# First stage of a four-part gated block: context loads moved ahead, the bias row made by ScalarE, one more odd bias addition on GpSimd

## The chip, the cores and the metric

One Trainium2 chip; the same program runs on 8 cores. The metric is device time in microseconds of the slowest core; an execution's time lies a little above the span of its slowest core. A core has TensorE (PE in the profile: matrix products and transposes, results in PSUM banks `ps`), VectorE (DVE), ScalarE (ACT), GpSimd (POOL) and SyncE (SP), which here only issues DMAs. The engines run side by side and meet at semaphores.

## The reference

`x` and `ctx_1024` are 8 batches of 256 rows by 256 columns. Four gated parts follow one another:

```
x = x + tanh(g_xattn[0]) * L0_xattn(layernorm(x), ctx)      # the changed stage
x = x + tanh(g_ffn[0])   * L0_ffn(layernorm(x), w_gate, w_up, w_down)
x = x + tanh(g_xattn[1]) * L1_xattn(ctx, layernorm(x))
x = x + tanh(g_ffn[1])   * L1_ffn(layernorm(x))
# L0_xattn(x1, x2): x1 @ W1.T + (sum over rows of x2 @ W2.T) / 256 + b   -> one bias row per batch
# L0_ffn: x, up, gate and their products rounded to 16 bits with ONE scale over the whole tensor,
#         weights rounded to 4 bits in blocks of 32
```

The scale of `L0_ffn` is the largest absolute value over all 8 batches, so no product of that part can begin before the whole first part has been normalised. Each core computes the first two parts for all 8 batches (its own batch first) and the last two for its own.

## The kernel before, in words

Every engine has a program written out by hand; within an engine the order is that of the code, and only semaphores tie the engines together. The changed stage is the first part and the start of the second, about the first 48 us. `x` is 16 tiles of 128 rows; a batch `b` (0 to 7) is two tiles, a "chunk" `h` (0 to 3) is two batches, loaded by one DMA (`x_load(h)`). The context arrives transposed in two loads, `ctx_load(0)` for batches 0 to 3 and `ctx_load(1)` for 4 to 7. SyncE's queue holds, in this order: chunk 0, the first part's weight `w0`, chunk 1, chunk 2, context 0, chunk 3, context 1, then `w_gate` (`wg`); the later weights wait for `wg` to land.

For each chunk VectorE makes row statistics (`a_stats`, lines 562 to 574), GpSimd the inverse deviation (line 396) and x minus its mean (line 404). TensorE transposes a batch (`a_turn`, 1349), ScalarE copies the transpose out of PSUM (`x_turned`, 1076), TensorE multiplies it by the centred weight (`a_product`, 1379; that weight is finished by VectorE in line 590), and VectorE adds x back (`a_product_in`, 602). Line 1396 is a small product for the mean, line 1408 the bias rows of the 8 batches from the context's column sums, which ScalarE makes (`context_sum`, 1082). VectorE turns those rows into a centred high and low part (625 to 633); TensorE then copies each row over 128 partitions with 16 "selection" products (1418). Six batches get their bias row straight from PSUM on VectorE (`a_bias`, 643), two (1 and 3) on GpSimd (`add_bias`, 425) after a copy by ScalarE (`bias_out`, 1113). Row sums of squares come from ScalarE (`squares`, 1124), absolute row maxima from VectorE (`a_largest`, 650), the second inverse deviation from GpSimd in four groups (`rstd_of`, 431 and 396).

Beside this runs the rounding of `wg`: block scales on VectorE (`weight_scale`, 544 to 548), a multiplication in three pieces on GpSimd (417), rounding on ScalarE (`weight_round`, 1087), and back to values on VectorE in three pieces (`gate_weight_value`, 662). Line 682 joins maxima and deviations to the one number whose spread over the partitions (`largest`, 1454) gives the scale; the quantised x (694) and the first real product (1506) follow. The function `warm` (1356) issues products whose result nobody reads.

## Time and profile before

| | before |
|---|---|
| median of 3 runs | 228.02 us (227.08 to 228.68) |
| profiled execution | 228.42 us |
| span of its slowest core (core 0) | 226.3 us |
| spans of all cores | 222.5 to 226.3 us |
| TensorE busy on core 0 | 200.8 us, 89% |
| VectorE busy | 185.5 us, 82% |
| ScalarE busy | 140.1 us, 62% |
| GpSimd busy | 125.2 us, 55% |

The profiled execution took 228.42 us, 2.1 us above its longest span. Busy shares are means over very different stages; what the first 48 us hang on is read from the chain of waits and from the timelines, and the cores differ there, because their loads land at different times. Times in rows count from the core's own first instruction.

### The profile page before, as it was taken

To read this page: it belongs to the slowest core of one execution; us is meant where nothing else is said; L and a number is where in the kernel's file an instruction comes from. 1 tells how busy PE (TensorE), PEld (TensorE's weight loads), DVE (VectorE), ACT (ScalarE), POOL (GpSimd) and SP (SyncE) were. 2 spreads that over 40 slices of the span, in tenths; PEclk is the share of its full clock that TensorE was granted. 3 is DMA by queue.
4 is the path that set the end of the run, shared out by engine and by line. 5 is a ranking of instruction groups with operands and counts; after the bars stand their busy time and mean duration, and the time that the engine had idled before them with its cause. 6 is when DMAs were issued, how large, how long until landed. Compare 5 with 4: busy or idle time off the path is not lost.

```text
span 225.8 us, 3494 instructions; the slowest of 8 cores (222.5 to 226.3 us)
## 1 busy us (share of the span) xinstructions
PE 202.7 (90%) x1212; PEld 175.8 (78%) x1212; DVE 185.2 (82%) x400; ACT 140.0 (62%) x260; POOL 125.0 (55%) x137
## 2 busy tenths in 40 slices
PE   2789999989999999999999249998998989999993
PEld 2679869967788787888888149887897867899993
DVE  0378989999999757799999989868788679787765
ACT  2046858458668646999999599666253470076550
POOL 6136857600058002999995599372399634564551
PEclk9999997999999999999999956999999999999998
DMA  4797484000000003000005999000000500000001
GB/s 113 212 349 274 151 265 126 3 0 0 0 0 4 0 0 96 0 0 0 0 3 192 337 280 308 0 3 0 1 3 0 134 5 3 0 0 4 0 0 46
DMA packets 7248, 16.44 MB, mean 73 GB/s; under 512 B 2296, under 2 KB 4928, under 8 KB 6720
## 3 DMA queue, kind: packets, MB, share of 16 engines
q1 hardware_dynamic: 6384, 15.83, 22.1%
q10 hardware_dynamic: 848, 0.40, 0.7%
q8 instruction: 9, 0.15, 0.3%
q14 instruction: 7, 0.06, 0.1%
HBM read 15.18 MB, written 1.05 MB: 72 GB/s over the span
## 4 chain that ended last, share of the span: by engine, by line
PE 37%; DVE 35%; ACT 12%; DMA 7%; issue 6%; POOL 1%; DVEq 0%; SPq 0%; POOLq 0%
PE ps L1343 13%; DVE gbuf L777 5%; PE ps L1379 5%; DMA ubuf<-in_L_xattn_WT 4%; DVE amx L704 4%; ACT ps L1236 3%; DVE amx L760 3%; PE ps L1615 2%; DVE sigbuf L771 2%; DVE amc L650 2%; PE ps L1799 2%; PE ps L1804 2%; PE ps L1800 2%; ACT sigbuf L1208 2%; ACT gbuf L1212 2%
## 5 line engine op out<-in xcount | busy, mean ns | idle before, releaser
L1356 PE MATMUL ps<-ones,ident 128*128 128x128 f32 x268 | 41.8, 317 | 12.4 <-DVE amx L823 6.0
L1356 PEld LDWEIGHTS ps<-ones,ident 128*128 128x128 f32 x268 | 39.0, 227 | 14.2 <-DVE amx L823 6.5
L1343 PE MATMUL ps<-xqh,wTh 128*128 128x512 f32 x94 | 37.5, 399 | 0.0
L1343 PE MATMUL ps<-xql,wTh 128*128 128x512 f32 x94 | 36.7, 390 | 0.0
L1343 PE MATMUL ps<-xqh,wTl 128*128 128x512 f32 x94 | 36.6, 389 | 0.0
L453 POOL TENSOR_SCALAR gbuf<-gbuf,sg 128x512 f32<-128x512 f32 x20 | 23.4, 1196 | 16.2 <-DVE gbuf L782 16.2
L1343 PEld LDWEIGHTS ps<-xql,wTh 128*128 128x128 f32 x94 | 17.6, 188 | 3.7
L1343 PEld LDWEIGHTS ps<-xqh,wTl 128*128 128x128 f32 x94 | 17.7, 188 | 3.4
L1343 PEld LDWEIGHTS ps<-xqh,wTh 128*128 128x128 f32 x94 | 17.7, 188 | 3.4
L1145 ACT COPY gbuf<-ps 128x512 f32<-128x512 f32 x24 | 13.9, 589 | 8.9 <-PE ps L1343 8.9
L704 DVE TENSOR_REDUCE amx<-gbuf 128x1 f32<-128x512 f32 x24 | 15.2, 679 | 4.4 <-ACT gbuf L1145 4.4
L1060 DVE SCALAR_TENSOR_TENSOR ubuf<-ps,ubuf 128x256 f32<-128x256 f32 x32 | 13.6, 479 | 5.1 <-PE ps L1343 5.1
L526 POOL TENSOR_TENSOR hidl<-ubuf,hidh 128x256 fp32r<-128x256 f32 x16 | 11.8, 739 | 10.8 <-ACT ubuf L1331 10.8
L410 POOL TENSOR_TENSOR ubuf<-ubuf,wabs 128x1536 f32<-128x1536 f32 x1 | 4.1, 4070 | 21.3 <-ACT ubuf L1091 21.3
L460 POOL TENSOR_SCALAR ubuf<-ubuf,cup 128x1536 f32<-128x1536 f32 (+2 forms) x9 | 12.4, 1402 | 5.6 <-DVE cup L804 5.6
L1379 PE MATMUL ps<-gbuf,ubuf 128*128 128x256 f32 x64 | 14.9, 384 | 0.4 <-DVE gbuf L590 0.4
L777 DVE CUSTOM_DVE_ANT_0 gbuf<-gbuf,sigbuf 128x2048 f32<-128x2048 f32 x6 | 14.3, 2382 | 0.7 <-ACT gbuf L1212 0.7
L760 DVE TENSOR_REDUCE amx<-ubuf 128x1 f32<-128x1024 f32 x12 | 14.5, 1206 | 0.0
L823 DVE CUSTOM_DVE_ANT_0 ubuf<-ps,ubuf 128x1536 f32<-128x1536 int16 (+2 forms) x9 | 13.9, 1576 | 0.6 <-ACT ps L1236 0.6
L396 POOL TENSOR_TENSOR rs<-ve,neghalf 128x4 f32<-128x4 f32 (+2 forms) x8 | 8.6, 1069 | 9.6 <-DVE ve L574 9.3
L1236 ACT ACTIVATE ps<-gbuf,magic,cup 128x1536 f32<-128x1536 f32 (+1 forms) x8 | 12.6, 1580 | 1.8 <-DVE amx L823 1.0
L1379 PEld LDWEIGHTS ps<-gbuf,ubuf 128*128 128x128 f32 x64 | 11.8, 190 | 2.5 <-DVE gbuf L590 0.6
(342 smaller groups left out, 538.8 us busy)
## 6 DMA issues: line engine op xcount, KB each, us to landing
xwbuf<-in_L_ffn_ff_w SPq DMA_DIRECT2D x2, 2048.0 KB, 17.7
x<-in_x SPq DMA_DIRECT2D x4, 512.0 KB, 11.5
ubuf<-in_ctxT SPq DMA_DIRECT2D x2, 1024.0 KB, 14.6
xwbuf<-in_L_ffn_q_w SPq DMA_DIRECT2D x1, 1024.0 KB, 5.5
xwbuf<-in_L_ffn_o_w SPq DMA_DIRECT2D x1, 1024.0 KB, 8.0
gbuf<-in_L_ffn_w_gate SPq DMA_DIRECT2D x1, 768.0 KB, 16.6
ubuf<-in_L_ffn_w_up SPq DMA_DIRECT2D x1, 768.0 KB, 4.8
ubuf<-in_L_ffn_w_down SPq DMA_DIRECT2D x1, 768.0 KB, 6.5
```

What stands on the lines that cost most here:

```text
L453: nc.gpsimd.tensor_scalar(piece, piece, sg[:, 1:2], MAGIC, ALU.mult, ALU.add).then_inc(g_rnd, 1)
L460: nc.gpsimd.tensor_scalar(ubuf[:, first:last], ubuf[:, first:last], cup[:, 0:1], MAGIC, ALU.mult, ALU.add)\
L704: nc.vector.tensor_reduce(amx[:, n:n + 1], g[:, m, CH * j:CH * j + CH], AX.X, ALU.max, apply_absolute_value=True)\
L760: nc.vector.tensor_reduce(amx[:, 24 + n:25 + n], u[:, 2 * h:2 * h + 2, CH * j:CH * j + CH], AX.XY, ALU.max)\
L777: nc.vector.tensor_tensor_reduce(g[:, m, :], g[:, m, :], low16(sig[:, m % 2, :], U16), 1.0, 0.0, ALU.mult, ALU.max, amx[:, 40 + m:41 + m]) ...
L823: nc.vector.tensor_tensor_reduce(ubuf[:, first:last], low_half(product_rounded(n), I16), low_half(ubuf[:, first:last], I16), 1.0, 0.0, ALU ...
L1060: ins = nc.vector.scalar_tensor_tensor(acc[:, t, :], expert_out(e, t), nG[:, t, e:e + 1], acc[:, t, :], ALU.mult, ALU.add)
L1145: nc.scalar.copy(g[:, m, CH * j:CH * j + CH], bank(2 + n % 6)).then_inc(g_ev, 1)
L1236: nc.scalar.activation(product_rounded(n), gbuf[:, first:last], ACT.Identity, scale=cup[:, 1:2], bias=magic[:])\
L1343: ins = mm(out_, w[w_], v[v_], start=start and n == 0, stop=stop and n == 2, skip_group_check=True)
L1356: mm(ps[:, bank_, 0:P], ident[:], ones[:], start=True, stop=True, skip_group_check=True)
L1379: ins = mm(bank2(2 + b % 3)[:, t, :], xT[:, k, c0:c0 + P], w0s[:, k, :], start=(k == 0), stop=(k == KD - 1), skip_group_check=True)
```

## The change

SyncE's queue now holds chunk 0, `w0`, chunk 1, context 0, context 1, chunk 2, chunk 3, `wg`. TensorE does the products of batches 0 to 3, then ten `warm` products in five pairs that each wait for context sums, then the bias rows (with a third small product that adds the scaled bias `b0`), and only then all transposes and all products of batches 4 to 7. The second half of the context sums for batches 4 to 7 is one VectorE reduction, the rest stays on ScalarE. ScalarE instead of VectorE makes the scaled row, its mean and its high part; VectorE keeps the low part. ScalarE also subtracts the mean for x's last chunk. Batch 5's bias addition moves from VectorE to GpSimd. `weight_scale(0, wg)` moves on VectorE from behind `a_product_in(3)` to behind the second bias addition, and GpSimd's three multiplications of `wg` move behind its bias additions; `weight_round` moves behind the squares of batch 5. The second inverse deviations come in three groups. Three semaphores of later stages become one counter with the same waits.

```diff
             x_load(1)
+            ctx_load(0)
+            ctx_load(1)
             x_load(2)
-            ctx_load(0)
             x_load(3)
-            ctx_load(1)
...
                 pow_half(rs[:, q], ve[:, q], a_var, h + 1, a_rstd)
+                if h == 3:
+                    break
...
             add_bias(0)
             add_bias(1)
-            rstd_of(0, 3, 1, 3)
-            rstd_of(3, 5, 2, 5)
-            rstd_of(5, 7, 3, 7)
-            rstd_of(7, 8, 4, 8)
+            add_bias(2)
+            for h in range(3):
+                gate_weight_inverse(h)
+            rstd_of(0, 4, 1, 5)
+            rstd_of(4, 7, 2, 7)
+            rstd_of(7, 8, 3, 8)
...
             a_product_in(1)
-            a_stats(2)
             a_product_in(2)
-            a_stats(3)
-
...
             a_product_in(3)
-            dve.wait_ge(ld_wg, 16)
-            weight_scale(0, wg)
+            dve.wait_ge(ld_ctx[1], 16)
+            nc.vector.tensor_reduce(csum[:, 1, 4:NB], ctxT[:, 1, cols(4).start:].rearrange("p (b n) -> p b n", n=S), AX.X, ALU.add)\
+                .then_inc(a_csum1, 1)
+            a_stats(2)
+            a_stats(3)
+            dve.wait_ge(a_row, 4)
+            nc.vector.scalar_tensor_tensor(rbl[:], rbs, rbm[:, 3:4], rbh[:].bitcast(F32), ALU.add, ALU.subtract).then_inc(a_rb, 1)
             a_product_in(4)
             a_product_in(5)
...
-            for b in DIRECT:
-                a_bias(b)
+            a_bias(0)
+            a_bias(2)
+            dve.wait_ge(ld_wg, 16)
+            weight_scale(0, wg)
+            a_bias(4)
+            a_bias(6)
+            dve.wait_ge(a_rbB, 3)
+            a_bias(7)
...
-            a_largest(0)
-            a_largest(2)
-            a_largest(1)
+            for b in (1, 3, 0, 2, 4):
+                a_largest(b)
             gate_weight_value(0)
-            for b in (4, 3, 6, 5, 7):
+            for b in (5, 6, 7):
                 a_largest(b)
...
             for b in range(4):
                 x_turned(b)
+            nc.scalar.copy(selr[:], sel8[:]).then_inc(tanh_sel_ready, 1)
+            act.wait_ge(ld_b0, 16)
+            nc.scalar.activation(b0, b0, ACT.Copy, scale=float(S)).then_inc(tanh_sel_ready, 1)
+            nc.scalar.activation(rbm[:, 0:1], tg[0:NB, 0:1], ACT.Copy, scale=1.0 / S).then_inc(a_row, 1)
+            for b in range(NB):
+                context_sum(b)
             x_turned(4)
             x_turned(5)
...
+            act.wait_ge(a_first, 2)
+            act.wait_ge(a_row, 1)
+            nc.scalar.activation(rbs, ps[0:NB, 5, 0:D], ACT.Identity, scale=rbm[:, 0:1], bias=zero[0:NB], accum_out=rsum[:]).then_inc(a_row, 1)
...
+            nc.scalar.activation(rbh[:], rbs, ACT.Identity, bias=rbm[:, 3:4]).then_inc(a_row, 1)
...
             x_turned(6)
             x_turned(7)
...
+            act.wait_ge(a_var, 4)
+            for t in range(12, NT):
+                nc.scalar.activation(x[:, t, :], x[:, t, :], ACT.Identity, bias=negm[:, t:t + 1]).then_inc(a_xm3, 1)
...
-            for b in (0, 2, 1, 4, 3, 6, 5, 7):
+            for b in (1, 3, 0, 2, 4, 5):
                 squares(b)
+            weight_round(0, wg)
+            squares(6)
+            squares(7)
...
             a_product(1)
-            a_turn(4)
-            a_turn(5)
             a_product(2)
...
             a_product(3)
-            a_turn(6)
-            a_turn(7)
-            a_product(4)
-
-            a_product(5)
-            pe.wait_ge(a_csum, KD * NB)
+            for done in (2, 4, 6, 8, 10):
+                pe.wait_ge(a_csum, done)
+                warm(2, 7)
             pe.wait_ge(a_c0, 4)
...
+                mm(ps[0:NB, 5, 0:D], csum[:, k, :], w0[:, 2 + k, :], start=(k == 0), stop=False)
+            mm(ps[0:NB, 5, 0:D], ident[0:NB, 0:NB], b0, start=False, stop=True).then_inc(a_first, 1)
+            for b in (4, 5, 6, 7):
+                a_turn(b)
+            for b in (4, 5, 6, 7):
+                a_product(b)
```

TensorE's order from the finished weight to the first selection product, before (`gbuf` holds the weight, `ubuf` the transposed x and the context, `ident` the identity for transposes and for `warm`):

```order
4 L1379 MATMUL ps<-gbuf,ubuf 128x256 x8
5 L1349 MATMUL ps<-ident,x 128x128 x8
6 L1379 MATMUL ps<-gbuf,ubuf 128x256 x4
7 L1396 MATMUL ps<-w0bar,ubuf 128x2 x4
8 L1379 MATMUL ps<-gbuf,ubuf 128x256 x4
9 L1349 MATMUL ps<-ident,x 128x128 x8
10 L1379 MATMUL ps<-gbuf,ubuf 128x256 x8
11 L1408 MATMUL ps<-ubuf,csum 8x256 x2
12 L1379 MATMUL ps<-gbuf,ubuf 128x256 x8
13 L1418 MATMUL ps<-rbh,selr 128x256
```

and after the change:

```order
4 L1395 MATMUL ps<-gbuf,ubuf 128x256 x12
5 L1410 MATMUL ps<-w0bar,ubuf 128x2 x4
6 L1395 MATMUL ps<-gbuf,ubuf 128x256 x4
7 L1372 MATMUL ps<-ones,ident 128x128 x10
8 L1422 MATMUL ps<-ubuf,csum 8x256 x2
9 L1423 MATMUL ps<-gbuf,ident 8x256
10 L1365 MATMUL ps<-ident,x 128x128 x16
11 L1395 MATMUL ps<-gbuf,ubuf 128x256 x16
12 L1433 MATMUL ps<-rbh,selr 128x256
```

Ten `warm` products and one small product are new; the bias rows stand behind four batches' products instead of six, and four transposes and four products (16 instructions each) stand between them and the selection.

VectorE's order from the last `a_product_in` on, before:

```order
36 L602 SCALAR_TENSOR_TENSOR sigbuf<-ps,rs,x 128x256 x4
37 L643 TENSOR_TENSOR sigbuf<-sigbuf,ps 128x512 x6
38 L650 TENSOR_REDUCE amc<-sigbuf 128x2 x3
39 L662 SCALAR_TENSOR_TENSOR gbuf<-gbuf,wabs 128x512
40 L650 TENSOR_REDUCE amc<-sigbuf 128x2 x5
41 L662 SCALAR_TENSOR_TENSOR gbuf<-gbuf,wabs 128x512
42 L682 ISA amn,pmax<-amc,rs 128x16
```

and after:

```order
28 L611 SCALAR_TENSOR_TENSOR sigbuf<-ps,rs,x 128x256 x8
29 L642 TENSOR_TENSOR sigbuf<-sigbuf,ps 128x512 x2
30 L550 TENSOR_REDUCE wabs<-gbuf 128x48
31 L552 TENSOR_SCALAR wabs<-wabs 128x48
32 L554 RECIPROCAL winv<-wabs 128x48
33 L642 TENSOR_TENSOR sigbuf<-sigbuf,ps 128x512 x3
34 L649 TENSOR_REDUCE amc<-sigbuf 128x2 x5
35 L667 SCALAR_TENSOR_TENSOR gbuf<-gbuf,wabs 128x512
36 L649 TENSOR_REDUCE amc<-sigbuf 128x2 x3
37 L667 SCALAR_TENSOR_TENSOR gbuf<-gbuf,wabs 128x512
38 L686 ISA amn,pmax<-amc,rs 128x16
```

The three instructions of `weight_scale` (L550 to L554) came before the fifth `a_product_in` and now come between the bias additions, of which there are five.

GpSimd's order around its bias additions, before:

```order
27 L417 TENSOR_TENSOR gbuf<-gbuf,winv 128x512 x3
28 L425 TENSOR_TENSOR sigbuf<-sigbuf,gbuf 128x512 x2
29 L431 TENSOR_SCALAR ve<-ss 128x6
30 L396 TENSOR_TENSOR rs<-ve,neghalf 128x6
31 L431 TENSOR_SCALAR ve<-ss 128x4
```

and after:

```order
26 L429 TENSOR_TENSOR sigbuf<-sigbuf,gbuf 128x512 x3
27 L421 TENSOR_TENSOR gbuf<-gbuf,winv 128x512 x3
28 L435 TENSOR_SCALAR ve<-ss 128x8
29 L397 TENSOR_TENSOR rs<-ve,neghalf 128x8
30 L435 TENSOR_SCALAR ve<-ss 128x6
```

The three pieces of `wg` now follow three bias additions instead of preceding two.

## Rows read from the trace of the kernel before

**Rows 1.** Spans and clocks of the cores, cores 0 and 1.
```profile
core 0: 226.3 us, clock 0.976
core 1: 225.8 us, clock 0.967
```

**Rows 2.** Chain that ended last, core 1, 10 to 48 us: start, length, work.
```profile
14.02 0.91 DVE gbuf L590 x2
...
14.98 3.72 PE ps L1379 x16
18.70 0.87 PE ps L1349 x8
19.57 1.73 PE ps L1379 x8
21.30 0.79 PE ps L1396 x8
22.09 1.83 PE ps L1379 x8
...
28.71 1.03 PE ps L1408 x4
29.74 3.67 PE ps L1379 x16
```

**Rows 3.** Timeline of VectorE; first row core 1, then core 0: start, length, instruction.
```profile
43.88 0.17 DVE L682 CUSTOM_DVE_ANT_0 amn<-amc,rs 128x16 f32<-128x16 f32 x1
...
11.03 0.91 DVE L590 TENSOR_SCALAR gbuf<-gbuf,wbar,tg 128x256 f32<-128x256 f32 x2
...
44.03 0.17 DVE L682 CUSTOM_DVE_ANT_0 amn<-amc,rs 128x16 f32<-128x16 f32 x1
```

**Rows 4.** Timeline of core 1, VectorE, and the first selection product of TensorE.
```profile
25.62 1.74 DVE L544 TENSOR_REDUCE wabs<-gbuf 128x48 f32<-128x1536 f32 x1
...
27.99 1.56 DVE L602 SCALAR_TENSOR_TENSOR sigbuf<-ps,rs,x 128x256 f32<-128x256 f32 x4
...
33.32 0.38 PE L1418 MATMUL ps<-rbh,selr 8*128 8x256 f32 x1
...
34.22 3.67 DVE L643 TENSOR_TENSOR sigbuf<-sigbuf,ps 128x512 f32<-128x512 f32 x6
```

**Rows 5.** Timeline of GpSimd, core 1; the last row is core 0's.
```profile
28.15 3.06 POOL L417 TENSOR_TENSOR gbuf<-gbuf,winv 128x512 f32<-128x512 f32 x3 [0.62 <-DVE winv L548]
...
35.01 2.51 POOL L425 TENSOR_TENSOR sigbuf<-sigbuf,gbuf 128x512 f32<-128x512 f32 x2 [3.80 <-ACT gbuf L1113]
...
37.99 1.33 POOL L396 TENSOR_TENSOR rs<-ve,neghalf 128x6 f32<-128x6 f32 x1
...
43.02 0.70 POOL L396 TENSOR_TENSOR rs<-ve,neghalf 128x2 f32<-128x2 f32 x1
```

**Rows 6.** ScalarE: timeline of core 1, then line 1124 on core 0 (ns min/median/max).
```profile
31.25 1.58 ACT L1087 ACTIVATE gbuf<-gbuf,magic 128x1536 f32<-128x1536 f32 x1 [1.66 <-POOL gbuf L417]
...
L1124 ACT ACTIVATE gbuf<-sigbuf x16: 406/408/430, 35.3 to 41.3; 128x256 f32<-128x256 f32 x16
```

**Rows 7.** Timeline of core 0: first users of x's fourth chunk and the second context load.
```profile
20.33 1.41 DVE L566 BATCH_NORM_STATS2 st<-x 128x6 f32<-128x256 f32 x4 [0.92 <-DMA x<-in_x]
...
23.87 0.42 ACT L1082 ACTIVATE ubuf<-ubuf 128x256 f32<-128x256 f32 x1 [0.56 <-DMA ubuf<-in_ctxT]
```

**Rows 8.** Busy time by stretch, core 0, then core 1; the clock stands after POOL.
```profile
27.50:31.00 3.50, 3.50 (x9) 2.03 (x8) 3.40 (x10) 0.60 (x1) 2.74 (x3) 0.51 0.79 248
...
36.50:40.00 3.50, 3.50 (x20) 3.50 (x19) 3.50 (x7) 3.50 (x19) 3.07 (x5) 0.53 0.51 159
```

**Rows 9.** Timeline of TensorE, core 0.
```profile
27.22 1.60 PE L1408 MATMUL ps<-ubuf,csum 128*8 128x256 f32 x4 [1.96 <-ACT ubuf L1082]
...
44.59 0.83 PE L1356 MATMUL ps<-ones,ident 128*128 128x128 f32 x6
...
45.26 0.60 PE L1426 MATMUL ps<-ident,gbuf 128*128 128x128 f32 x4
```

More of the change, by code:

```diff
@@ L411, in weight_value, with gate_weight_inverse @@
                     .then_inc(w_deq, 1)
-            for h in range(3):
+            def gate_weight_inverse(h):
                 third = slice(WBLK // 3 * h, WBLK // 3 * (h + 1))
@@ L599, in a_product_in @@
                 dve.wait_ge(a_rstd, b // 2 + 1)
-                dve.wait_ge(a_xm, TB * b + TB)
+                if b < 6:
+                    dve.wait_ge(a_xm, TB * b + TB)
+                else:
+                    dve.wait_ge(a_xm3, TB * b + TB - 12)
                 for t in range(TB * b, TB * b + TB):
@@ L1080, in context_sum @@
                 act.wait_ge(ld_ctx[b // 4], 16)
-                for k in range(KD):
+                for k in range(KD if b < 4 else 1):
                     nc.scalar.activation(ctxT[:, k, cols(b)], ctxT[:, k, cols(b)], ACT.Copy, accum_out=csum[:, k, b:b + 1])\
@@ L1094, in _ @@
                 x_turned(b)
+            nc.scalar.copy(selr[:], sel8[:]).then_inc(tanh_sel_ready, 1)
[4 more added lines that the diff above has]
+                context_sum(b)
             x_turned(4)
             x_turned(5)
-            context_sum(0)
-            context_sum(1)
-            context_sum(2)
-            context_sum(3)
+            act.wait_ge(a_first, 2)
+            act.wait_ge(a_row, 1)
+            nc.scalar.activation(rbs, ps[0:NB, 5, 0:D], ACT.Identity, scale=rbm[:, 0:1], bias=zero[0:NB], accum_out=rsum[:]).then_inc(a_row, 1)
+            act.wait_ge(a_row, 2)
+            nc.scalar.activation(rbm[:, 3:4], rsum[:], ACT.Copy, scale=-1.0 / D).then_inc(a_row, 1)
+            act.wait_ge(a_row, 3)
+            nc.scalar.activation(rbh[:], rbs, ACT.Identity, bias=rbm[:, 3:4]).then_inc(a_row, 1)
+            nc.scalar.activation(rbm[:, 1:3], rsum[:].to_broadcast([NB, 2]), ACT.Copy, scale=1.0 / D).then_inc(a_row, 1)
             x_turned(6)
             x_turned(7)
-            context_sum(4)
-            context_sum(5)
-            context_sum(6)
-            context_sum(7)
-            nc.scalar.copy(selr[:], sel8[:]).then_inc(tanh_sel_ready, 1)
-            weight_round(0, wg)
+            act.wait_ge(a_var, 4)
+            for t in range(12, NT):
+                nc.scalar.activation(x[:, t, :], x[:, t, :], ACT.Identity, bias=negm[:, t:t + 1]).then_inc(a_xm3, 1)
             def bias_out(i):
@@ L1116, in _ @@
             bias_out(1)
+            bias_out(2)
             def squares(b):
@@ L1399, in _ @@
             a_product(3)
[L1400 to L1405 removed]
+            for done in (2, 4, 6, 8, 10):
+                pe.wait_ge(a_csum, done)
+                warm(2, 7)
             pe.wait_ge(a_c0, 4)
+            pe.wait_ge(a_csum, KD * NB - 4)
+            pe.wait_ge(a_csum1, 1)
+            pe.wait_ge(tanh_sel_ready, 4)
             for k in range(KD):
[L1408 to L1411 removed]
+                mm(ps[0:NB, 5, 0:D], csum[:, k, :], w0[:, 2 + k, :], start=(k == 0), stop=False)
[4 more added lines that the diff above has]
+                a_product(b)
             pe.wait_ge(a_rb, 1)
[L1413 removed]
             for i in range(2):
@@ L1437, in down_turn @@
                 ins.then_inc(w_turned, 1)
-            for done in (1, 2, 3):
-                pe.wait_ge(a_even, done)
-                warm(2, 5)
-            for done in (1, 3, 5, 7):
+            for done in (1, 3, 5, 7, 9):
                 pe.wait_ge(a_ss, done)
@@ L1456, in largest @@
                 ins.then_inc(mx_all, 1)
-            pe.wait_ge(a_rbB, 2)
+            pe.wait_ge(a_rbB, 3)
             pe.wait_ge(a_even, len(DIRECT))
-            for done in (10, 12, 14):
+            for done in (11, 13, 15):
                 pe.wait_ge(a_ss, done)
@@ L1464, in _ @@
             warm(3, 0)
+            pe.wait_ge(a_rstd2, 2)
+            warm(3, 0)
             pe.wait_ge(a_rstd2, 3)
-            warm(3, 0)
-            pe.wait_ge(a_rstd2, 4)
             warm(2, 0)
```

52 lines of the change are left out of this document (19 added, 33 removed).

## The prediction

> **What bounds the kernel now.** I read the table of cores first, then the chain of waits of two cores, then timelines. The cores' spans lie close together [rows 1], but they get there differently. I measure each core from W, the start of line 590, which finishes the centred weight: before it nothing of the change can matter, since chunk 0, `w0` and chunk 1 keep their places in the queue. The end of the changed stage is line 682, the joined maximum, since every product of the second part waits for it.
>
> On core 1 [rows 2, 3] W is 14.02 and line 682 starts at 43.88: 29.86 us. The chain runs through TensorE's products and transposes, ScalarE's sums and VectorE's additions; no load stands in it after W. The first selection product starts at 33.32 [rows 4], W + 19.30. On core 0 W is 11.03 and line 682 starts at 44.03: 33.00 us, 3.14 more. There the fourth chunk and the second context load are waited for [rows 7], TensorE stands idle 1.96 us before the bias rows [rows 9], and the granted clock is then at 0.51, the 1.2 GHz level, from 27.5 to 31 us [rows 8]. So core 1 starts late and loses nothing; core 0 starts early and loses 3.1 us to the context. The change moves the context up. It helps core 0's kind; the question is what it adds to a core that computes all the time.
>
> **Up to the selection, on core 1.** TensorE's work in the new order, from W: products start at 0.96; two batches 3.72; the third 1.73; the small mean product 0.79; the fourth batch 1.83 [rows 2]. That is 9.03. Ten `warm` products: three of them (x6 in the row, two passes each) cover 45.26 - 44.59 = 0.67 us [rows 9], 0.22 each, so 2.23: 11.26. The context must be summed by then. Loads land in queue order; the second context load ends where chunk 3 ended before, in bytes, so at about 20.3 (line 566 waited until then [rows 7]), and the third and fourth chunks at some 22 and 23.9 (between and at those two rows). Core 1 reaches W + 11.26 at 25.3, core 0 at 22.3: both loads of context have landed, VectorE's reduction (1024 elements, at the 1.74 of line 544 for 1536 [rows 4] some 1.2) and ScalarE's half sums too. So here the warm products wait for nothing; they are pure length. The bias rows: 1.03 for two instructions [rows 2], plus a third at 3.72/8 = 0.47: 12.76. Four transposed batches: 0.87 twice [rows 2], plus 0.4 because the third waits for ScalarE's copy of the first (estimate; none to 1.1, two copies): 14.90. Four batches of products, twice 3.72: **22.34**. Before it was 19.30, so the selection starts **3.04 later**. Nothing was removed from TensorE; what hid two products, the row's work on VectorE (2.6 us), was already covered by the last two batches' products, so ScalarE's taking it over is worth nothing here. VectorE's statistics, the last mean subtraction on ScalarE and the row's low part all fit beside TensorE's products; I cost them at nothing, and if x's third chunk came 2 us later than I take it, they and the transposes would slip by about 1 us on core 0 and by nothing on core 1.
>
> **From the selection S to line 682, before:** 43.88 - 33.32 = 10.56. VectorE adds the six bias rows from S + 0.90 and works without a gap, and GpSimd's and ScalarE's work lies under it. **After:** two additions at 3.67/6 = 0.61 [rows 4] end at S + 2.12; `weight_scale`, 27.99 - 25.62 = 2.37 [rows 4], which stood where VectorE waited for products, ends at S + 4.49. GpSimd begins its additions at S + 1.69 (35.01) and takes 2.51/2 = 1.255 each [rows 5], three of them: S + 5.46. Only then its three pieces of `wg`, 3.06 [rows 5], S + 8.58 with hand-offs of 0.06. `weight_round`, 1.58 [rows 6], S + 10.2. Behind it on ScalarE stand the squares of batches 6 and 7; a square takes (41.3 - 35.3)/15 = 0.40 [rows 6], so batch 6 is done at S + 11.0. GpSimd's second group takes 0.3 + 1.33 for 6 columns [rows 5]: S + 12.65; its last group 0.28 + 0.70 [rows 5]: **S + 13.6**. VectorE's own work (five additions, the scale, eight maxima, two value pieces) would be ready a little earlier. So this part grows by **3.0**. What was off the path (`wg`'s rounding, finished before the selection) is now on it, in a line through four engines. Moving batch 5's addition saves VectorE 0.61 and costs GpSimd 1.255, in front of that line.
>
> **From line 682 to the first product.** TensorE's first transpose of `wg` waits for a value piece, S + 10.85; behind it stand 0.5 us of transposes and 14 `warm` products, 3.12, before the spread of the maximum: S + 14.5 against S + 13.9 if it followed line 682 as before (0.28 later). **0.6.**
>
> **The clock.** From the selection on TensorE has only five pairs of `warm` (about 2.2 us of work in 7) and then 3 us or more of nothing until the value piece. On core 0 an idle time of 1.96 us was followed by the low level; on core 1 it fell after the selection products and returned at about 40 [rows 8, 9]. I take it as low when the work resumes, for one more stretch like that of core 0, 3.4 us; work at 1.2 GHz takes twice as long, so 1.7 is lost, and the 14 `warm` products are on the path. Ends: 0 and, if all of the 3.6 us of queued work runs slow, 3.6. [...]
>
> **Sum** on core 1: 3.04 + 3.0 + 0.6 + 1.7 = 8.4; 225.8 + 8.4 = 234.2. Core 0: 11.03 + 22.34 + 13.6 = 46.97, 2.9 after 44.03, with 0.6 and 1.7: 226.3 + 5.2 = 231.5. The slowest becomes core 1's kind. The profiled execution took 2.1 more than its longest span: 236.3, 7.9 above its 228.42. The median before is 0.4 lower: **235.9**. The rest of the program is shifted as a whole; the semaphores that were merged wait for the same events.
>
> **Rivals.** (1) *The clock stays up* over the gap: 235.9 - 1.7 = 234.2. For it: cores 0 and 1 show the low level at different places [rows 8], so it is certain at none. 0.16. (2) *No core starts as late as core 1 in the timed runs*: W at 14.02 depends on when `w0` lands. Then core 0's kind sets the time: 231.5 + 2.1 - 0.4 = 233.2, without the clock's share 231.5. 0.12. (3) *The moved loads land later than I take them*, since two large loads now run back to back: chunk 3 two us later costs 1 to 2 us on the early cores and less on the late: up to 237.8. 0.05. (4) *Within 1%*: VectorE's relief decides. It sheds 2.6 us of row work and 0.6 of addition and gains 1.2 of reduction and 0.5 of low part; if products of batches 4 to 7 run under it faster than 3.72 a pair, and `wg`'s line ends under the maxima, 228 stays. It needs both; the rows show TensorE without a gap there. 0.05. (5) *Faster*: core 0's late context is what sets the slowest core in most executions, its 3.14 us go, and the tail hides its additions: 228.0 - 3.1 = 224.9. It decides only if the selection on core 0 starts more than 3 us earlier than its 33.5; my sum gives 11.03 + 22.34 = 33.4, so no gain. 0.03. The forecast itself: 0.59.
>
> **Numbers.** Predicted 235.9. Low end 231.5: rival 2 with the clock up, taking in the lateness of one core; high end 238.2: the clock's upper end, 1.9 above the forecast, and 0.4 for transposes. This leaves out the last two rivals and a little of each tail. One per cent (2.3 us) is what a measurement of this kernel can tell from no change. Slower by over 1%: 0.59 + 0.16 + 0.12 + 0.05 = 0.92; within 1%: 0.05; faster: 0.03.
>
> **What the new profile would show.** Right: from line 596 to the first selection product about 22.3 us on every core, whatever its loads; ten warm products at full pace; from the selection to line 686 about 13.6; the chain through GpSimd's pieces of `wg`, `weight_round` and the last squares; a low clock somewhere from the selection to the first product. Wrong: a wait for a load in TensorE's products of batches 4 to 7, VectorE without gaps between them, or `weight_round` finished before the maxima; a clock at 1.00 throughout would take back 1.7.

## The result, and the profile after

The changed kernel takes **251.03 us** in the median of five executions (249.83 to 251.13) against 228.02 (227.08 to 229.38): a ratio of 1.102, 95% interval 1.098 to 1.106. The direction was predicted, the size was not: 23.0 us lost instead of 7.9, and 251 lies far above the predicted range. In some executions, of any of these kernels, only some of the cores run at the low clock of which this section tells; where a time needs it, the number of cores stands beside it.

The table of cores is again the first view: one line for each core, its span and its mean granted clock. After the change:

```profile
core 0: 249.2 us, clock 0.845
core 1: 249.1 us, clock 0.840
core 2: 244.1 us, clock 0.851
```

[Rows 1] had 0.976 and 0.967. No wait explains a mean of 0.84 over 249 us in which TensorE is busy for 91%. On the page of after, the row of the granted clock in 40 slices shows where it is lost:

```profile
PEclk9998887668888888888888875688888899999999
```

Before, all slices but two were at 9. The views by stretch put a number to it. The columns are those of [rows 8]; the clock stands after POOL. Core 0 after:

```profile
20.00:24.00 4.00, 4.00 (x24) 3.68 (x24) 2.09 (x5) 0.33 (x2) 0.00 (x0) 0.81 0.36 148
...
60.00:120.00 60.00, 59.97 (x252) 48.95 (x251) 48.25 (x72) 42.10 (x65) 23.18 (x21) 0.81 0.03 9
...
198.00:240.00 42.00, 40.16 (x283) 36.30 (x282) 31.13 (x82) 19.20 (x49) 20.60 (x24) 1.00 0.08 20
```

and the same 60 us of core 0 before:

```profile
60.00:120.00 60.00, 59.64 (x270) 48.99 (x269) 53.34 (x66) 49.50 (x57) 38.72 (x30) 1.00 0.05 10
```

The chip has a third level, **0.81**, beside the 1.00 and 0.50 that the trace of before showed. With TensorE busy all the time in both, after gets 252 matrix products done where before got 270. In steps of half a microsecond, cores 0 and 1 fall to 0.81 at 19 to 19.5 us, cores 2 to 7 between 31.5 and 33, always in pairs of neighbours; all stay there, but for the half clock in between, until 193.5 to 196.5 us, and then run at 1.00 to the end. What TensorE did on core 2 before it fell:

```profile
12.20 5.45 PE L1395 MATMUL ps<-gbuf,ubuf 128*128 128x256 f32 x24 [0.40 <-DVE gbuf L596]
...
20.10 2.39 PE L1372 MATMUL ps<-ones,ident 128*128 128x128 f32 x20
22.56 1.02 PE L1422 MATMUL ps<-ubuf,csum 128*8 128x256 f32 x4
...
26.41 7.36 PE L1395 MATMUL ps<-gbuf,ubuf 128*128 128x256 f32 x32
```

The last row is four batches of products one behind another. The clock of core 2 fell at 32, 5.6 us into it. Before, no more than two batches' products ever stood in a row [rows 2]: transposes, the mean product or the bias rows came between.

**How much of the 23 us is this?** The stage ends on TensorE with the first real product. Core 0 before: W 11.03, line 682 at 44.03 [rows 3], first product 3.89 later at 47.92, end 226.3: 178.4 us for the rest. Core 0 after: W 12.66, first product 57.80, end 249.2: 191.4 us for the same rest. So **13.0 us** are lost behind the stage, where not one instruction was meant to change. Of the 9.9 us in front of it, 1.6 are a later W (before, core 1 had 14.02) and 8.2 are the stage.

The stage by the steps of the prediction. The columns are: W to the first selection product; from there to line 682 or 686; from there to the first product.

| | selection | maximum | first product | together |
|---|---|---|---|---|
| before, core 1 | 19.30 | 10.56 | 3.89 | 33.75 |
| forecast | 22.34 | 13.6 | 6.2 | 42.1 |
| after, core 2 | 22.46 | 14.29 | 5.93 | 42.7 |
| after, core 0 | 24.94 | 14.28 | 5.92 | 45.1 |

Cores 3 to 7 took 42.6 to 42.9 us together, core 1 took 46.0. So the forecast of the stage was good to 0.8 us on the cores that fell late, and cores 0 and 1, which fell 12 us earlier, lost 2.5 to 3.3 more. The chain of core 2 from the selection on (start, length, work) is the one predicted, through four engines:

```profile
36.78 2.49 POOL sigbuf L429 x2
39.27 3.03 POOL gbuf L421 x3
...
42.32 1.58 ACT gbuf L1091
...
44.68 0.91 PE ps L1442 x4
45.59 4.86 PE ps L1372 x28
```

Its last row is the 14 `warm` products in front of the spread of the maximum: 4.86 us at 0.81 and partly 0.50, where I had 3.12. The chain does not pass through line 686: the maximum stood ready at 48.2, and the spread had to wait for the last of these products, at 50.45.

### The profile page after: what moved, and what is told of

The parts are those of the page before. It is cut to its first block, busy times and chain, and to the rows that moved or that the text cites. A ratio compares the mean times of both kernels' runs of the same rounds, so it can differ in the third digit from the quotient of the medians.

```text
span 249.2 us, 3516 instructions; the slowest of 8 cores (244.1 to 249.2 us)
## 1 busy us (share of the span) xinstructions
PE 226.2 (91%) x1226; PEld 196.5 (79%) x1226; DVE 184.7 (74%) x395; ACT 143.3 (58%) x264; POOL 120.0 (48%) x132
## 3 DMA queue, kind: packets, MB, share of 16 engines
q1 hardware_dynamic: 6384, 15.83, 19.9%
## 4 chain that ended last, share of the span: by engine, by line
PE 70%; DVE 8%; issue 7%; DMA 6%; POOL 4%; ACT 4%; DVEq 0%; SPq 0%; POOLq 0%
PE ps L1359 37%; PE ps L1372 10%; DMA ubuf<-in_L_xattn_WT 3%; PE ps L1395 3%; PE ps L1628 3%; PE ps L1812 2%; PE ps L1817 2%; PE ps L1813 2%; DMA gbuf<-skew 1%; DMA skew<-gbuf 1%; POOL gbuf L421 1%; POOL sigbuf L429 1%; DVE ubuf L1018 1%; PE ps L1442 1%; PE ps L1620 1%
## 5 line engine op out<-in xcount | busy, mean ns | idle before, releaser
L1372 PE MATMUL ps<-ones,ident 128*128 128x128 f32 x280 | 46.8, 335 | 12.8 <-DVE amx L827 5.9
L1372 PEld LDWEIGHTS ps<-ones,ident 128*128 128x128 f32 x280 | 44.6, 247 | 14.4 <-DVE amx L827 6.2
L1359 PE MATMUL ps<-xqh,wTh 128*128 128x512 f32 x94 | 41.7, 444 | 0.0
L1359 PE MATMUL ps<-xqh,wTl 128*128 128x512 f32 x94 | 40.7, 433 | 0.0
L1359 PE MATMUL ps<-xql,wTh 128*128 128x512 f32 x94 | 40.7, 433 | 0.0
L1359 PEld LDWEIGHTS ps<-xql,wTh 128*128 128x128 f32 x94 | 20.5, 218 | 4.2
L1359 PEld LDWEIGHTS ps<-xqh,wTh 128*128 128x128 f32 x94 | 20.5, 219 | 3.8
L1359 PEld LDWEIGHTS ps<-xqh,wTl 128*128 128x128 f32 x94 | 20.5, 218 | 3.8
L1064 DVE SCALAR_TENSOR_TENSOR ubuf<-ps,ubuf 128x256 f32<-128x256 f32 x32 | 13.6, 477 | 5.1 <-PE ps L1359 5.1
L532 POOL TENSOR_TENSOR hidl<-ubuf,hidh 128x256 fp32r<-128x256 f32 x16 | 11.8, 741 | 10.7 <-ACT ubuf L1347 10.7
L1395 PE MATMUL ps<-gbuf,ubuf 128*128 128x256 f32 x64 | 16.4, 418 | 0.4 <-DVE gbuf L596 0.4
L781 DVE CUSTOM_DVE_ANT_0 gbuf<-gbuf,sigbuf 128x2048 f32<-128x2048 f32 x6 | 14.5, 2412 | 2.4 <-ACT gbuf L1228 2.4
L764 DVE TENSOR_REDUCE amx<-ubuf 128x1 f32<-128x1024 f32 x12 | 14.5, 1212 | 1.5 <-ACT ubuf L1215 1.3
L397 POOL TENSOR_TENSOR rs<-ve,neghalf 128x4 f32<-128x4 f32 (+3 forms) x7 | 7.7, 1106 | 13.6 <-DVE ve L580 13.4
```

The costliest lines, as they stand in the source:

```text
L764: nc.vector.tensor_reduce(amx[:, 24 + n:25 + n], u[:, 2 * h:2 * h + 2, CH * j:CH * j + CH], AX.XY, ALU.max)\
L781: nc.vector.tensor_tensor_reduce(g[:, m, :], g[:, m, :], low16(sig[:, m % 2, :], U16), 1.0, 0.0, ALU.mult, ALU.max, amx[:, 40 + m:41 + m]) ...
L1064: ins = nc.vector.scalar_tensor_tensor(acc[:, t, :], expert_out(e, t), nG[:, t, e:e + 1], acc[:, t, :], ALU.mult, ALU.add)
L1359: ins = mm(out_, w[w_], v[v_], start=start and n == 0, stop=stop and n == 2, skip_group_check=True)
L1372: mm(ps[:, bank_, 0:P], ident[:], ones[:], start=True, stop=True, skip_group_check=True)
L1395: ins = mm(bank2(2 + b % 3)[:, t, :], xT[:, k, c0:c0 + P], w0s[:, k, :], start=(k == 0), stop=(k == KD - 1), skip_group_check=True)
```

## The experiments

The question is what brings 0.81. Two things in front of the fall are new: ten `warm` products where TensorE used to pause, and the longer runs of products, three batches' at 12 us and four batches' at 26 us. The first four kernels take these apart; each ran beside the kernel before on the same chip.

**No warm products.** From the changed kernel:

```diff
-            for done in (2, 4, 6, 8, 10):
-                pe.wait_ge(a_csum, done)
-                warm(2, 7)
```

> The changed kernel without the ten warm products in front of the bias rows; their waits go too, the later ones stay. The changed kernel spends most of its span at a granted clock of 0.81, which the kernel before never shows. Theory R (run length: the clock falls to 0.81 where three or four batches of products stand back to back, as they do here with or without the warm products): stays at 0.81, 249 to 251 us. Theory W (the ten warm products are the excess load): clock 1.00 outside short low stretches, 231 to 236 us. Theory G (what matters is that TensorE no longer pauses between its first product and the selection): now TensorE waits 2 to 3 us before the bias rows, so the clock stays up, 231 to 236 us. W and G are told apart by the next kernel.

251.24 us (two executions), ratio 1.105 [1.096, 1.113]. All cores of the profiled execution were at 0.84 to 0.86; in the other, cores 0, 1, 6 and 7 were, and cores 2 to 5 stayed at 0.94 to 0.97. Core 4, TensorE:

```profile
22.76 1.02 PE L1419 MATMUL ps<-ubuf,csum 128*8 128x256 f32 x4 [2.29 <-DVE csum L625]
...
26.61 7.21 PE L1395 MATMUL ps<-gbuf,ubuf 128*128 128x256 f32 x32
```

TensorE now rests 2.29 us before the bias rows, and the clock falls all the same, at 32.5 to 34.5. The `warm` products are not the cause. Cores 1 and 2 were at 0.50 from 24 to 31 us, so they had run at 1.00 for only some 3 us when they fell at 34, each together with its neighbour (0 and 3), which had been at 1.00 all along: the work of one core does not settle when that core falls.

**Warm products in the kernel before.** The reverse edit:

```diff
-            pe.wait_ge(a_csum, KD * NB)
+            for done in (8, 10, 12, 14, 16):
+                pe.wait_ge(a_csum, done)
+                warm(2, 7)
```

> The kernel before, with ten warm products in five pairs in front of its bias rows, each pair waiting for context sums, where TensorE had stood idle. Theory W: the granted clock falls to 0.81 for most of the span and the time goes to 240 to 250 us. Theory R: no run of three batches here, so the clock stays at 1.00 and the time is 226 to 230 us. Theory G: the pause of 0.5 to 2 us is nearly closed, so the clock falls as under W.

228.58 us (eight executions), 1.006 [1.004, 1.008]; never 0.81. Continuous work in place of the pause costs 1.2 us at most and does not bring the fall.

**Pairs.** The changed kernel with its runs of products broken up by its own instructions, nothing added or removed:

```diff
-            a_product(2)
...
+            a_product(2)      # now behind the mean product
...
-            for b in (4, 5, 6, 7):
+            for b in (4, 6):
                 a_turn(b)
-            for b in (4, 5, 6, 7):
+                a_turn(b + 1)
                 a_product(b)
+                a_product(b + 1)
```

> The changed kernel with its products in pairs: the small mean product moves ahead of the third batch, and the transposes of batches 4 and 5, then their products, then those of 6 and 7, instead of four transposes and four products. The ten warm products stay and TensorE has no pause. Theory R: clock 1.00, 231 to 236 us. Theories W and G: clock 0.81 for most of the span, 248 to 252 us.

**235.2 us** (234.66, 235.73), 1.034 [1.025, 1.043]; no core at 0.81 in the profiled execution, and no mean under 0.956 in the other. Its busy times on core 6, the slowest:

```profile
26.00:36.00 10.00, 9.52 (x52) 7.90 (x49) 5.43 (x19) 4.90 (x13) 3.29 (x6) 1.00 0.67 219
60.00:120.00 60.00, 59.18 (x275) 48.01 (x274) 53.24 (x72) 47.95 (x65) 32.05 (x26) 1.00 0.03 9
```

From its first product, 54.58, to its end at 232.9 it took 178.3 us, as before (178.4). The same work in another order is worth 16 us: 13.0 behind the stage, and within it W to first product 42.3 against 45.1 on core 0 of after (42.6 to 42.9 on the cores that fell late). This is also, by chance, what I had forecast for the change: 235.2 against 235.9.

**Three in a row in the kernel before.**

```diff
             a_product(1)
+            a_product(2)
             a_turn(4)
             a_turn(5)
-            a_product(2)
```

> The kernel before with one change of order: the transposes of batches 4 and 5 stand behind the third batch's products, so that three batches run back to back (some 5.5 us), as in the changed kernel. Theory R: the clock falls to 0.81 at about 20 us and the time is 240 to 250 us. Theories W and G: no warm products are added and the pause stays, 226 to 230 us.

227.79 us (eight executions), 1.001 [0.998, 1.005]; never 0.81, though its first run is as long as that of after. TensorE, core 0:

```profile
13.27 5.45 PE L1379 MATMUL ps<-gbuf,ubuf 128*128 128x256 f32 x24 [0.40 <-DVE gbuf L590]
```

Three batches in a row did not suffice there. That leaves the run of four, or both together. The next four kernels were to tell: only the first run broken, only the second, a run of four in the kernel before, and the rounding of `wg` put back in front.

**Only the first run broken** (the first half of the edit of the pairs):

```diff
-            a_product(2)
...
+            a_product(2)      # behind the mean product
```

> The changed kernel with only the first half of the pairing: the small mean product stands ahead of the third batch, so no three batches run back to back there; batches 4 to 7 keep their four back-to-back products (7.4 us). Theory F (four batches back to back on all cores, after the bias rows, bring the clock of 0.81): it falls at 32 to 34 us on every core, 249 to 252 us. Theory T (the three in a row near 14 us bring it): clock 1.00 outside short low stretches, 234 to 237 us.

**Only the second run broken** (the second half of it):

```diff
-            for b in (4, 5, 6, 7):
+            for b in (4, 6):
                 a_turn(b)
-            for b in (4, 5, 6, 7):
+                a_turn(b + 1)
                 a_product(b)
+                a_product(b + 1)
```

> The changed kernel with only the second half of the pairing: batches 4 and 5 are transposed and multiplied, then 6 and 7; the three batches in a row near 14 us stay. Theory F: clock 1.00 outside short low stretches, 234 to 237 us. Theory T: 0.81 from about 20 us on, 249 to 252 us. Both may hold on different dies: cores 0 and 1 of the changed kernel fell at 19.5 us, the others at 32 us.

The first took 250.3 and 248.38 us, the second 250.41, 235.0 and 248.43. But on this chip the kernel before itself took 249.03, 229.49 and 240.59, with pairs of its cores at 0.81 to 0.92 in the mean. These two runs decide nothing; they show that **chips differ**, and that on this one the kernel before falls too.

**Four in a row in the kernel before.**

```diff
-            a_product(4)
-
-            a_product(5)
             pe.wait_ge(a_csum, KD * NB)
...
+            a_product(4)
+            a_product(5)
             a_product(6)
             a_product(7)
```

> The kernel before, with the products of batches 4 and 5 moved behind the bias rows, so that four batches run back to back there, as in the changed kernel, but after a longer pause of TensorE and without new warm products. Theory F, if four in a row is enough whatever stands before it: 0.81 from about 33 us on, 246 to 252 us. If the load before the four counts too (no pause, warm products), the clock stays at 1.00 and the time is 229 to 232 us, the bias rows' products being 3.7 us later against the selection by some 2 us.

234.08 and 233.79 us, no 0.81, on the same chip. But it is only in part a test of a run at full clock. TensorE, core 2, then core 4:

```profile
26.27 1.88 PE L1405 MATMUL ps<-ubuf,csum 128*8 128x256 f32 x4 [3.91 <-ACT ubuf L1082]
28.08 9.15 PE L1379 MATMUL ps<-gbuf,ubuf 128*128 128x256 f32 x32
...
28.61 7.74 PE L1379 MATMUL ps<-gbuf,ubuf 128*128 128x256 f32 x32
```

With nothing in front of the context sums TensorE rested 3.91 us, and on most cores the run of four then ran largely at the half clock (9.15 us for what takes 7.2 above). On core 4, though, the clock was back at 1.00 from 29.75 us, and on its neighbour, core 5, from 30.8: they ran 6.5 and 6 us of the four batches at full clock and did not fall, where core 2 of after fell 5.6 us into them.

**The rounding of `wg` early**, added to the pairs, for the second term of the prediction. `weight_scale` goes behind the fifth `a_product_in`, GpSimd's three pieces before its bias additions, and on ScalarE:

```diff
+            weight_round(0, wg)
             ...
-            weight_round(0, wg)   # stood behind the squares of batch 5
```

> The changed kernel with the products in pairs (as the run before of that kind, 235.2 us, clock 1.00) and the rounding of w_gate put back ahead of the bias additions: weight_scale behind the fifth a_product_in on VectorE, GpSimd's three pieces ahead of its additions, weight_round ahead of the copies of the bias rows. My sum put 3.0 us on this line behind the selection: 231.5 to 233 us, and line 686 starts some 11 us after the first selection product instead of 14.1. Rival: VectorE's and GpSimd's other work is nearly as long, so that only 1 us or less comes back, 234 to 235.5 us.

245.5 to 248.3 us (four executions), with 0.81 on one to three pairs of cores, on this chip, though no run in this kernel is longer than two batches (core 4 fell at 30.7, behind batches 4 and 5). Inside the profiled execution the pairs differ, and that is the cleanest view of what the level costs: core 2 and core 4, same program, same execution:

```profile
60.00:120.00 60.00, 59.17 (x272) 48.28 (x271) 53.20 (x69) 48.18 (x62) 34.62 (x27) 1.00 0.04 10
```

```profile
60.00:120.00 60.00, 59.96 (x244) 49.31 (x243) 48.80 (x66) 42.90 (x59) 27.88 (x23) 0.81 0.03 9
```

Core 2 ended at 230.3 us, core 4 at 243.7: 13.4 us apart.

To separate the two runs of products the same edits went to a chip on which the kernel before took 227.11 (226.64 to 227.36), together with the changed kernel itself:

> The changed kernel itself, on the chip of the next three, as their measure. If this chip leaves the kernel before at a clock of 1.00 (225 to 229 us), the changed one is at 0.81 for most of its span on all or most pairs of cores: 249 to 252 us.

248.64 us, 1.095 [1.089, 1.101]; all cores at 0.81 from 33 to 34 us on, none at 19. So the early fall of cores 0 and 1 in the first profile is no fixed part of it; the second is.

> The changed kernel with only the small mean product moved ahead of the third batch, on a chip that carries the kernel before at full clock, if it is one. Theory F (the four batches back to back after the bias rows bring 0.81): 0.81 from 31 to 33 us on, 248 to 252 us. Theory T (the three in a row near 14 us bring it): 1.00, 234 to 237 us.

248.11 us (four executions, 247.87 to 248.29), every one with 0.81, on two, three or all four pairs, in the profiled one from 33 to 34 us.

> The changed kernel with batches 4 and 5 transposed and multiplied, then 6 and 7, and the three in a row left near 14 us. Theory F: 1.00 outside short low stretches, 234 to 237 us. Theory T: 0.81, 248 to 252 us.

**235.84 us** (234.77, 236.92), 1.039 [1.027, 1.051]; no 0.81 in the profiled execution, and means of 0.946 and more on every core of the other, with the first run of three batches left whole. On this chip the two are cleanly apart: the run of four brings the fall, the run of three does not, and breaking the run of four with 1 us of transposes is enough.

**A break without a change of order.** Eight products with one row of operands and 128 columns between the second and the third batch of the four, everything else as in the changed kernel:

```diff
             for b in (4, 5, 6, 7):
+                if b == 6:
+                    for _ in range(8):
+                        mm(ps[:, 7, 384:512], ones[0:1, :], ones[0:1, :], ...)
                 a_product(b)
```

> The changed kernel with eight light products between the products of batch 5 and 6: one row by one row, 128 columns, some 1.8 us in which TensorE is busy but nearly all of its array holds nothing; the order is otherwise that of the changed kernel. If the four batches in a row bring 0.81 by the load of the array, this break prevents it: 1.00 outside short low stretches, 236 to 239 us (1.8 us for the break). If what helps in the paired kernel is something else about its order, 0.81 stays: 250 to 254 us.

237.91 us (236.71, 239.12), 1.048 [1.035, 1.061]; no 0.81. TensorE, core 2, had no pause:

```profile
31.17 2.05 PE L1429 MATMUL ps<-ones 1*128 1x128 f32 x16
```

An engine that stays busy with nearly empty products escapes the fall; work was added and 10.7 us gained against the changed kernel on that chip. So neither a busy TensorE nor the changed order of transposes and products is enough for the fall; what the break takes away is full products standing one behind another. The light products have a price of their own: on core 2 the granted clock was at 0.50 from 34 to 37 us, and the two batches behind them took 5.41 us instead of 3.6 (core 3 was similar). That low clock is not what kept 0.81 away: on the other six cores the two batches behind the break ran at 1.00. Core 0:

```profile
34.00:37.00 3.00, 3.00 (x15) 2.64 (x15) 0.88 (x2) 0.00 (x0) 0.00 (x0) 1.00 0.26 50
```

On a fourth chip (before: 228.16 us, 13 executions), **three and one**: the same light products before the last batch.

```diff
+                if b == 7:
```

> The changed kernel with the eight light products one batch later: three batches back to back (5.5 us), the break, then one. Theory F reads two ways. If a run of more than 5.5 us is needed, the clock stays at 1.00 outside short low stretches and the time is 236 to 239 us, like the kernel with the break in the middle. If three are enough after the bias rows' products and the transposes, 0.81 comes at 31 to 33 us as in the changed kernel: 249 to 253 us.

238.82 us (238.6, 239.0), 1.047 [1.042, 1.052]. The second run of three did not bring the fall. The changed kernel itself was not run on this chip, so this stands against its fall on the others. But cores 4 to 7 fell earlier, in or just after the *first* run of three (14.29 to 19.9 on core 4), and came back by themselves:

```profile
19.00:24.00 5.00, 5.00 (x29) 4.55 (x28) 2.10 (x7) 2.36 (x12) 0.00 (x0) 0.81 0.70 286
24.50:38.00 13.50, 13.17 (x78) 10.48 (x77) 7.66 (x28) 4.96 (x13) 3.80 (x6) 1.00 0.65 188
```

They were at 0.81 for some 6 us, then ran the second run of three at full clock. So the level is not always kept until 195 us, and it can come during a run of three. On this chip it also comes far from these products: cores 4 to 7 were at 0.81 for 4 to 5 us again between 118 and 127 us.

**The early rounding again**, same edit:

> The changed kernel with its products in pairs and w_gate's rounding put back ahead of the bias additions. With the clock at 1.00, the start of line 686 after the first selection product is 12.7 us (seen on the undisturbed cores of a chip that didn't hold the clock), against 14.1 with the rounding late and 10.6 in the kernel before; the time goes from 235.2 to 232.5 to 234 us. Rival: 0.81 comes back here, as it did on that other chip: 245 to 249 us.

233.09 us (232.45, 233.74), 1.022 [1.016, 1.028], the best version with the context ahead: about 2.1 us less than the pairs, measured on another chip. From the selection to line 686 it is 12.70 us against 14.14, and to the first product 4.12. (Cores 4 and 5 show 0.81 for 3 us around 23.) VectorE, core 0:

```profile
46.34 0.18 DVE L686 CUSTOM_DVE_ANT_0 amn<-amc,rs 128x16 f32<-128x16 f32 x1 [2.56 <-POOL rs L397]
```

VectorE now waits 2.56 us for GpSimd's deviations: with the rounding out of the way, the third bias addition and the coarser groups of deviations are next in line.

**The third GpSimd addition by itself**, in the kernel before (batch 5's bias to GpSimd, three groups instead of four):

```diff
-        DIRECT = (0, 2, 4, 6, 7, 5)
+        DIRECT = (0, 2, 4, 6, 7)
...
+            add_bias(2)
-            rstd_of(0, 3, 1, 3)
-            rstd_of(3, 5, 2, 5)
-            rstd_of(5, 7, 3, 7)
-            rstd_of(7, 8, 4, 8)
+            rstd_of(0, 4, 1, 5)
+            rstd_of(4, 7, 2, 7)
+            rstd_of(7, 8, 3, 8)
...
```

> The kernel before with one part of the change alone: batch 5's bias addition on GpSimd, with the third copy by ScalarE and the second deviations in three groups; loads, products and w_gate's rounding stay. VectorE saves 0.61 us behind the selection, but GpSimd adds 1.26 in front of the deviations, which are nearly last there already. My sum by the rows of before: no gain or up to 0.5 us worse, 227 to 229 us. Rival: VectorE alone sets this part, 0.6 us faster, 226.5 us.

228.95 us in eight of ten executions, 1.003 [1.001, 1.006]. The stretch grows from 10.56 to 11.39 us: of the 3.6 us, this alone makes 0.8. The other two executions took 246.89 and 241.28 us, with cores 0 to 3 at 0.83 to 0.88 in the mean and cores 4 to 7 at 0.97 to 0.98. TensorE's order up to the selection is that of the kernel before here, with no more than two batches in a row. So on this chip four cores of a die can fall with no longer run at all, as the kernel before itself shows once in 13 executions (230.02 us, these four cores at 0.93).

**Four in a row in the kernel before, kept warm**: the earlier test mended. Besides moving products 4 and 5, pairs of `warm` products fill the wait for the context sums:

```diff
-            pe.wait_ge(a_csum, KD * NB)
+            for done in range(9, KD * NB + 1):
+                pe.wait_ge(a_csum, done)
+                warm(2, 7)
```

> The kernel before with batches 4 and 5 multiplied behind the bias rows, so that four batches run back to back, and with sixteen warm products in pairs that wait for context sums in front of the bias rows, so that TensorE isn't at the low clock when the four begin (without them it was, and 0.81 didn't come). Theory F: 0.81 from about 32 us on, 246 to 250 us. Rival, that the changed kernel's earlier work (no pause since 13 us) is needed too: 1.00 outside short low stretches, 229 to 232 us.

231.72 and 244.55 us. In the profiled execution (the first) a run of four at full clock did *not* bring 0.81, core 0:

```profile
28.56 7.17 PE L1379 MATMUL ps<-gbuf,ubuf 128*128 128x256 f32 x32
```

(Cores 4 to 7 were at 0.81 from 113 to 119 us and at no other time.) In the second, cores 0 to 3 had a mean of 0.88, which is what two of the ten executions of the kernel just above showed on the same cores of the same chip without a run of four. So this fall can't be put down to the run, and in the kernel before no run of four has been shown to bring one.

**All kernels with the context ahead, side by side.** With the four batches in a row, 0.81 was there for most of the time, on all cores or on some, in each of 15 executions (seven of the changed kernel, two without its `warm` products, six with only the first run broken). With the run of four broken it was there in none of ten on the three chips on which the kernel before keeps its clock (but for one execution), apart from the few microseconds told above, and in six of seven on the chip where the kernel before falls in two of three.

## Why the prediction was wrong, point by point

- **Up to the selection, 3.04 later: right.** 22.4 to 22.7 us after W on cores 2 to 7 of after, against 22.34. The context was there in time and the `warm` products ran at full pace (2.39 us for ten, with 2.23 forecast). On cores 0 and 1 the low level made it 24.9.
- **Selection to the maximum, 3.0 more: the line through four engines was right, its last step too small.** Measured 3.6 to 3.7. Up to the last step each hand-off on core 2 is within 0.13 us of the sum: additions end at S + 5.58 (forecast 5.46), pieces 8.59 (8.58), rounding 10.19 (10.2), second group 12.70 (12.65). Then comes a row that had 0.19 us before (2 columns of the same operation):

```profile
46.48 0.69 POOL L435 TENSOR_SCALAR ve<-ss 128x2 f32<-128x2 f32 x1
47.26 0.69 POOL L397 TENSOR_TENSOR rs<-ve,neghalf 128x2 f32<-128x2 f32 x1
```

  It lies beside VectorE's value piece, which starts at 46.44 and takes 0.69:

```profile
46.44 0.69 DVE L667 SCALAR_TENSOR_TENSOR gbuf<-gbuf,wabs 128x512 f32<-128x512 f32 x1
```

  It took 0.69 or 0.70 on every core of after and of the pairs, always beside that piece, and 0.19 in both runs with the early rounding, where VectorE was idle just then. The Trainium skill, page "GPSIMD Engine Reference", section "1. Specifications", says that GpSimd shares its way into the on-chip memory with VectorE and is held up by VectorE instructions that read two inputs from there; the value piece is one, and the trace agrees, with 0.5 us. It did not lengthen the stage: in after and in the pairs alike the spread waits for the `warm` products behind the first value piece, and not for the maximum. In the pairs on core 2, at full clock, the spread starts at S + 14.71, against 14.5 in the sum, and the maximum would have let it start at 14.4.
- **Maximum to the first product, 0.6, and the low clock, 1.7: right in kind, close in size.** The half clock stands somewhere between 37.5 and 53 us on the cores of after and of the pairs, from the thin `warm` products behind the selection on. In the pairs the step takes 4.12 us on core 2, whose clock stayed at 1.00 from 44 us on, and 5.5 on the seven others, where it was back at 1.00 and fell to 0.50 a second time from about 46 to 50 us: the two terms are 0.2 and 1.4. The 0.2 is under its forecast because the maximum itself came 0.5 later; growth up to the maximum and behind it together had been put at 3.6 and was 3.8. Rival 1, the clock staying up, did not come about.
- **"The slowest becomes core 1's kind": half right.** W lay at 11.2 to 12.7 on the cores of after, earlier than core 1's 14.02. Where the sum expected a core that starts late, the slowest was one that fell early.
- **"The rest of the program is shifted as a whole": wrong, and this is the step that failed.** It set the price of everything behind the first product at nothing, and it was 13.0 us. I had costed the new run of four batches' products by its length, twice 3.72, and asked what waits for it, not what it does to the engine's clock. The trace of before showed two levels, and I built rival, range and the sentence on the clock on these two. With the stage's share, 0.81 costs 251.0 - 235.2 = 15.8 us (on one and the same chip, where no core fell early, 248.64 - 235.84 = 12.8); what is left, 7.8 over the 227.4 of that chip's kernel before, is the forecast's 7.9. It is made of 3.3 up to the selection, 3.6 up to the maximum and 0.2 to 1.6 behind it. So the total for a full clock came out right, with two terms 0.3 and 0.2 too small and the low clock's 0.3 too large. That it agrees to 0.1 us is partly luck: the sum had its slowest core start at W = 14.02, and the slowest of the pairs started at 12.33. The missing level took it away.

By the Trainium skill, page "TensorE: Matmul & The Clock Gate", Part 1, there is a third state at 13/16 of full clock, 1.95 GHz, set by a limiter of peak current, reached some 5 to 20 us after a third core of a die starts dense products and held while the load lasts. The level of this case, 0.81, agrees, and so does its being held for some 160 us in after. It should have been a rival. Three things in the runs differ from the rule. The kernel before runs dense products on all eight cores, with TensorE of core 0 busy for 59.64 of the 60 us from 60 to 120, and stays at 1.00; on three chips none of its cores has a mean under 0.956 in 15, 3 and 12 executions, and one execution more shows a fall on one die. The cores often come by pairs while the rest of their die stays at 1.00 (cores 4 and 5 without 6 and 7 in the execution shown above), though on one chip a whole die fell together. And in the three-and-one kernel it was let go after about 6 us with TensorE still busy throughout. By the rule alone the kernel before would also have been at 0.81, and the change would have cost nothing by it; the measurement decides.

**What stays open.** Why cores 0 and 1 of after, and cores 4 to 7 of the three-and-one kernel, fell behind a run of three, while eight executions of the kernel before with such a run did not; what, beside the run of four, the changed kernel has that the kernel before lacks, since the run at full clock did not bring the fall there; why much longer runs of other products do not bring it (between 75.5 and 86 us core 0 of before has 48 products of 512 columns with no break); and why the level was held through the thin stretch of 36 to 54 us in after but let go at 24 us in the other. TensorE's products of the first three batches stand in a row in both; no run here separates what else may decide, such as what the other cores do at the same moment. The stretch of core 0 of before with the 48 products, in the columns of [rows 8]:

```profile
75.50:86.00 10.50, 10.50 (x48) 8.64 (x46) 6.08 (x10) 6.08 (x10) 0.00 (x0) 1.00 0.00 0
```

Nor was any version found that beats the kernel before: the nearest, three batches in a row in it, is level.

## What to carry to other kernels

Read the clock before reading any wait: when a change makes a stage slower *and* the untouched rest too, the table of cores and the clock by stretch tell it in two views. A reordering that puts full products of TensorE behind one another is not free because the engine was busy anyway. Here small work that has to be done somewhere was worth most between such runs: the transposes of two batches, put between the products, gave 12.8 us (248.64 to 235.84). It is no rule for every run of products: this program has longer ones at 1.00. And try such an edit on more than one chip and more than twice: the same kernel took 229 and 249 us on one of them, and on another chip one kernel took 229 us eight times, and 241 and 247 us once each.

## What the runs showed of the hardware that was not expected

- A granted clock of 0.81 that comes to two neighbouring cores within a microsecond of each other and can last from 32 to 194 us, or for 6 us. On a stretch where TensorE is busy all the time it cost 7 to 10% of the work done (252 against 270 and 244 against 272 products in 60 us), less than the 19% of the clock.
- Eight products with one row of operands, 2.05 us of busy time in the middle of the run of four, kept all cores from it; on cores 2 and 3 the half clock began about 3 us after their start, on the six others it did not.
- A GpSimd instruction of two columns took 0.69 instead of 0.19 us beside a VectorE instruction with two inputs.
